# Recommender tower on one core: gathered features laid out by feature instead of by sample

## The chip, the core and the metric

The kernel runs on one core of a Trainium2 chip. The core has TensorE (matmul; its weight loads are listed apart as PEld), VectorE (DVE), ScalarE (ACT), GpSimd (POOL) and SyncE (SP), which issue their own instruction streams and meet through semaphores. SBUF and PSUM have 128 partitions. The metric is the device time of one execution in microseconds (us); lower is better.

## What is computed

For each of 2048 samples, 26 embedding rows of 128 numbers are looked up and put beside one dense row. All 351 pairs of these 27 vectors are multiplied (a Gram matrix), the products and the dense row go through three layers:

```python
e = jnp.stack([tbl_0[ids[:, 0]], ..., tbl_25[ids[:, 25]]], axis=1)      # 2048 x 26 x 128
combined = jnp.concatenate([e, r_dense_x[:, None, :]], axis=1)          # 2048 x 27 x 128
interact = jnp.einsum('bfd,bgd->bfg', combined, combined)
z = interact[:, _TRIU_I, _TRIU_J]                                       # 351 pairs
h = jnp.concatenate([z, r_dense_x], axis=1)
h = jnp.maximum(h @ W_top1 + b_top1, 0.0)                               # 479 -> 512
h = jnp.maximum(h @ W_top2 + b_top2, 0.0)                               # 512 -> 256
y = h @ W_top3                                                          # 256 -> 1
```

## The kernel before

The 2048 samples are 16 tiles of 128 (`P`), taken as 8 superblocks of two tiles (`SB` = 256 samples, t = 0 and 1). Superblock 0 and the last one are written out; the six between run in a loop of two.

Twenty of the 26 features are gathered. GpSimd issues one indirect DMA per feature and tile (line 274, 20 per tile, 320 in all), which brings 128 rows into `rows[:, t, slot, :]`. There is one row buffer for each t. Before it refills one, GpSimd waits until the last group of that tile of the superblock before was drained, and for the row numbers (`gather_ids`), which SyncE loads after the same drain (lines 248 to 250). The other six features come from tables of 1000 rows that lie in SBUF: VectorE builds one-hot columns (line 671), TensorE multiplies them with the table in two halves (line 320) into `lookp`.

TensorE transposes the gathered rows in six groups of up to four features (line 341) into two PSUM banks in turn, so that the 128 numbers of a vector stand on the partitions. ScalarE drains each group into `features` (`drain_rows`, lines 525 to 536, through the helper on line 523), and each lookup likewise (`drain_lookup`, lines 551 to 555).

`features` holds two superblocks by parity, 256 samples of 32 words each (27 features and five zeros): sample by sample. Within a tile the samples stand in an order of their own: sample 32 j + q stands at place 4 q + j. The numbers of the rows for the lookups are brought into that order once (line 628).

The Gram stage (`gram`, lines 352 to 367) does one small product for each sample, 128x32 times 128x27, in four column tiles j of TensorE, so that four neighbouring places of `features` go to four column tiles. The 128 products of a tile are 256 matmul instructions in the profile, since each of these fp32 products is two. ScalarE copies the two PSUM tiles to `grams`, VectorE transposes them in 32x32 blocks (line 682) and packs the upper triangle into `z` (line 691), TensorE transposes `z` (line 349), and the layers follow one superblock later (lines 381, 394, 404, 413).

At the start `features` also serves as a landing place for the tables, the ids and a weight, before the first features are written. The order on each engine is written out by hand in `superblock`; nothing is planned by a cost model.

Of the kernel before, what the change touches and what calls it, by code (L numbers as in the profile page):

```python
# [21 lines left out]
def dlrm_tower(nc, dense, ids, tables, w1, b1, w2, b2, w3, out):  # L22
    fp32, f32r = mybir.dt.float32, mybir.dt.float32r
# [4 lines left out]
    P = 128  # L28
    B, D = dense.shape
    NF = len(tables)  # L30
    F = NF + 1
    FP = 32

    TILES = B // P
    SUPER = TILES // 2
    SB = 2 * P
# [5 lines left out]
    QUADS = P // 4  # L42
# [3 lines left out]
    LOOKUPS = [[1, 2], [5, 7], [8], [10]]  # L46
# [8 lines left out]
    NG, NO = len(GATHERED), len(ONEHOT)  # L55
# [9 lines left out]
    QG = QUADS // GP  # L65
# [44 lines left out]
    with ctx:  # L110
        def sb(name, shape, dt):
            return ctx.enter_context(nc.sbuf_tensor(name, shape, dt))

        def pb(name, shape, dt):
            return ctx.enter_context(nc.psum_tensor(name, shape, dt))

        def sem(name):
            return ctx.enter_context(nc.semaphore(name))

        gather_ids = sb("gather_ids", [P, 2, NF], i32)  # L120
        ids_rows = sb("ids_rows", [P, SB], fp16)
# [5 lines left out]
        ids_all = sb("ids_all", [P, NL, 2, SB], fp16)  # L127
        onehot = sb("onehot", [RP, HOTS, CH, SB], f32r)
        rows = sb("rows", [P, 2, NG + 1, D], fp32)
        features = sb("features", [P, 2, SB, FP], fp32)  # L130


        raw = features[:, 1].rearrange("p c f -> p (c f)")
        table_raw = raw[0:RP, 0:NO * CH * D].rearrange("p (o k d) -> p o k d", o=NO, k=CH)
        w1z_raw = raw[0:ZK, NO * CH * D:NO * CH * D + ZC * N1].rearrange("p (c n) -> p c n", c=ZC)
        raw_words = features[:, 0].rearrange("p c f -> p (c f)")
        ids_raw = raw_words[:, 0:TILES * NF].bitcast(i32).rearrange("p (t f) -> p t f", t=TILES)
        ids_half = raw_words[:, TILES * NF:TILES * NF + SB // 2].bitcast(fp16).rearrange("p (t k) -> p t k", t=2)[:, :, 0:SUPER * NO]
        denseT = sb("denseT", [P, 2, SB], fp32)
# [16 lines left out]
        fillp = [pb(f"fillp{i}", [P, 512], fp32) for i in range(2)]  # L156
# [3 lines left out]
        idsp = mlpp[0:SUPER * NO, 0, 0:P].bitcast(fp16)  # L160
# [16 lines left out]
        ids_ready = sem("ids_ready")  # L177
# [5 lines left out]
        pads_zeroed = sem("pads_zeroed")  # L183
# [19 lines left out]
        def wait_filled(eng, s, name):  # L203
            bank, count = fill_of(s, name)
            eng.wait_ge(bank_filled[bank], count)
            return bank

        def wait_drained(eng, s, name):
            bank, count = fill_of(s, name)
            eng.wait_ge(bank_drained[bank], count)  # L210

        def run_of(fs):
            return slice(fs[0], fs[-1] + 1, fs[1] - fs[0] if len(fs) > 1 else 1)
# [74 lines left out]
        def _(pe):  # L288
# [63 lines left out]
            def gram(s, parity, t):  # L352

                for name in ROWT[t][-2:]:
                    wait_drained(pe, s, name)
                pe.wait_ge(lookup_drained, s * NL + NL)
                for g in range(GP):

                    if g == 0 and not (isinstance(s, int) and s == 0 and t == 0):
                        pe.wait_ge(gram_drained, (s * 2 + t) * GP)  # L360
                    for q in range(QG):
                        at = t * P + 4 * (g * QG + q)
                        for j in range(4):
                            last = pe.matmul(gramp[g][32 * j:32 * j + 32, q * F:(q + 1) * F],  # L364
                                             features[:, parity, at + j, :], features[:, parity, at + j, 0:F],
                                             start=True, stop=True)
                    last.then_inc(gram_filled, 1)

# [52 lines left out]
            def superblock(s, parity):  # L421
# [26 lines left out]
                if ahead:  # L448
                    ids_fill(s, s + 1, 1)
                gram(s, parity, 0)  # L450
                if not ahead:
                    rows_fill(s, 1, 0)
                    rows_fill(s, 1, 1)
                    layer2(s - 1, 0)
                    rows_fill(s, 1, 2)
                    z_fill(s, s, 0)
                    for g in (3, 4, 5):
                        rows_fill(s, 1, g)
                    gram(s, parity, 1)
                    layer2(s - 1, 1)  # L460
                    layer3(s - 1)
                    z_fill(SUPER, s, 1)
                    next_layer1(s - 1)

                    layer1_dense(parity, 0)
                    layer1_dense(parity, 1)
                    for n in range(N1 // P):
                        layer1(SUPER, n)
                    layer2(s, 0)
                    layer2(s, 1)  # L470
                    layer3(s)
                    return
# [17 lines left out]
                if mlp:  # L490
                    layer3(s - 1)
                gram(s, parity, 1)
                if mlp:
                    next_layer1(s - 1)
# [26 lines left out]
        def _(act):  # L521
            def copy(o, i):
                return act.activation(o, i, ACT.Copy)  # L523

            def drain_rows(s, parity, t, g):
                bank = wait_filled(act, s, ("rows", t, g))
                dst = features[:, parity, t * P:(t + 1) * P, :].rearrange("d (q j) f -> d f j q", j=4)
                src = fillp[bank][:, :].rearrange("d (f j q) -> d f j q", j=4, q=QUADS)
                fs = GROUPS[g]
                if NF in fs:  # L530
                    copy(dst[:, run_of(fs)], src[:, 0:len(fs)])
                    at = fs.index(NF) * P
                    last = copy(denseT[:, parity, t * P:(t + 1) * P], fillp[bank][:, at:at + P])
                else:
                    last = copy(dst[:, run_of(fs)], src[:, 0:len(fs)])
                last.then_inc(bank_drained[bank], 1)
# [13 lines left out]

            def drain_lookup(s, parity, g):
                act.wait_ge(looked_up, s * NO + AT[g] + len(LOOKUPS[g]))
                dst = features[:, parity, :, :].rearrange("d c f -> d f c")[:, run_of(LOOKUPS[g])]
                n = len(LOOKUPS[g])
                copy(dst, lookp[:, 0:n * SB].rearrange("d (f c) -> d f c", f=n)).then_inc(lookup_drained, 1)

# [26 lines left out]
            def superblock(s, parity):  # L583
                mlp = not (isinstance(s, int) and s == 0)
                ahead = not (isinstance(s, int) and s == SUPER - 1)
                for g in range(3):
                    drain_rows(s, parity, 0, g)
                if mlp:
                    high_z(s, 1)
                for g in (3, 4, 5):  # L590
                    drain_rows(s, parity, 0, g)
# [29 lines left out]
                if ahead:  # L621
# [3 lines left out]
            act.wait_ge(ids_transposed, 1)  # L625

            act.wait_ge(ids_rows_zeroed, 1)
            copy(ids_rows[0:SUPER * NO, :].rearrange("k (t q j) -> k t j q", j=4, q=QUADS),
                 idsp.rearrange("k (t j q) -> k t j q", j=4, q=QUADS)).then_inc(ids_ready, 1)
            for k in range(NO):  # L630

                if k in AT:
# [22 lines left out]
        def _(dve):  # L655
            def build(it, s, k):

                g = max(x for x in range(NL) if AT[x] <= k)
                j = k - AT[g]
                if j == 0:
                    wait_drained(dve, it, ("ids", g))

                if k >= HOTS:
                    dve.wait_ge(looked_up, s * NO + k - HOTS + 1)
                elif k == 0 and not (isinstance(s, int) and s == 0):
                    dve.wait_ge(looked_up, s * NO)
                for c in range(CH):  # L670
                    last = dve.tensor_scalar(onehot[:, k % HOTS, c, :], ids_all[0:RP, g, j, :],  # L671
                                             float(c), None, ALU.is_equal)
                last.then_inc(onehot_built, 1)
# [33 lines left out]
            def superblock(s):  # L707
                mlp = not (isinstance(s, int) and s == 0)
                ahead = not (isinstance(s, int) and s == SUPER - 1)
                if mlp:  # L710
                    low_z(s, s * 2, 1)
                if ahead:
                    for k in range(3):
                        build(s, s + 1, k)
                pack(s, 0)
                if ahead:
                    build(s, s + 1, 3)
                    build(s, s + 1, 4)
                low_z(s, s * 2 + 1, 0)
                if ahead:  # L720
                    build(s, s + 1, 5)
                if mlp and ahead:
                    y_copy(s - 1)
                pack(s, 1)
                if not ahead:
                    y_copy(s - 1)
# [14 lines left out]
            for k in range(NO):  # L741
                split(k)
                build(-1, 0, k)
            dve.memset(features[:, 0, :, F:FP], 0.0).then_inc(pads_zeroed, 1)
            dve.wait_ge(w1z_hi_ready, 1)
            dve.tensor_tensor(w1z_lo[:, :, :], w1z_raw, w1z_hi[:, :, :], ALU.subtract).then_inc(w1z_lo_ready, 1)

            dve.wait_ge(lo_ready, NO)
            dve.wait_ge(w1z_lo_ready, 1)
            dve.memset(features[:, 1, :, F:FP], 0.0).then_inc(pads_zeroed, 1)  # L750
            superblock(0)
            with dve.Fori(0, SUPER // 2 - 1) as i:
                superblock(i * 2 + 1)
# [28 lines left out]
```

## Time and profile before

| | before |
|---|---|
| median of three runs | 458.86 us (453.96 to 461.74) |
| the profiled execution | 455.52 us, of it span 453.7 us |
| TensorE busy, weight loads busy | 327.3 us (72%), 293.9 us (65%) |
| ScalarE busy | 181.7 us (40%) |
| VectorE busy | 159.4 us (35%) |
| GpSimd busy | 323.8 us (71%) |
| granted TensorE clock, mean | 0.875 |

Busy time is that of instructions on the engine. "Idle" is the engine's time just before an instruction, and the name behind it is what ended that idle time; "issue" is idle time in which the engine waited for nothing that the profile shows. The chain of work that ended last is followed back from the last instruction. Matmuls are pipelined, so the time of a single one is longer than its share of the stream.

### The profile page before, as it was taken

How to read it: one execution, taken by the hardware profiler on the slowest of the kernel's cores; microseconds unless marked ns; L12 is line 12 of the kernel's file. 1: busy time of each engine (PE TensorE's matmuls, PEld its weight loads, DVE VectorE, ACT ScalarE, POOL GpSimd, SP SyncE). 2: the span in 40 equal slices, each digit the busy share in tenths (PEclk: the TensorE clock that was granted, in tenths of full speed). 3: DMA queues.
4: the chain of work that ended last, by engine and by line, in shares of the span. 5: the costliest groups of instructions: out<-in, count | busy, mean ns of one | idle time of the engine just before them, and what ended most of it. 6: DMA issues, size and time to landing. Idle time of an engine off the chain costs nothing.

```text
span 453.7 us, 13877 instructions
## 1 busy us (share of the span) xinstructions
PE 327.3 (72%) x5842; PEld 293.9 (65%) x5842; DVE 159.4 (35%) x857; ACT 181.7 (40%) x281; POOL 323.8 (71%) x327
## 2 busy tenths in 40 slices
PE   1402778799866897678866897569956897765677
PEld 0402757688765897578766787468855896654466
DVE  0652557238120660237120751118220480202030
ACT  3223254573524345443514353342714436332422
POOL 6877867777777777777777777777777777777400
PEclk9965989999958999799958998689978899788879
DMA  5563111221221212121211212121121212112100
GB/s 122 184 193 105 37 45 51 64 62 44 60 58 54 58 53 62 55 62 48 60 55 52 62 48 62 55 62 48 52 62 53 62 48 60 54 53 56 36 4 1
DMA packets 18080, 27.92 MB, mean 62 GB/s; under 512 B 8987, under 2 KB 11675, under 8 KB 18024
## 3 DMA queue, kind: packets, MB, share of 16 engines
q0 software_dynamic: 10240, 20.99, 16.4%
q1 hardware_dynamic: 7784, 6.07, 4.8%
q8 instruction: 49, 0.80, 0.7%
q14 instruction: 7, 0.06, 0.0%
HBM read 27.03 MB, written 0.01 MB: 60 GB/s over the span
## 4 chain that ended last, share of the span: by engine, by line
POOL 56%; issue 20%; PE 9%; DMA 7%; ACT 4%; SPq 3%; POOLq 1%; ACTq 0%; DVE 0%
POOL rows L274 56%; DMA features<-in_W_top 6%; PE lookp L320 4%; ACT features L523 3%; SPq L233 2%; PE gramp L364 2%; PE mlpp L404 1%; PE mlpp L394 1%; DMA rows<-in_tbl,gather_ids 1%; PE mlpp L413 0%; PE mlpp L381 0%; PE fillp L341 0%; ACT w1z_hi L523 0%; ACT h L572 0%; POOLq L110 0%
## 5 line engine op out<-in xcount | busy, mean ns | idle before, releaser
L274 POOL DMA_INDIRECT rows<-in_tbl,gather_ids x320 | 323.0, 1009 | 101.2 <-issue 96.6
L671 DVE TENSOR_SCALAR onehot<-ids_all 125x256 fp32r<-125x256 f16 x384 | 87.3, 301 | 74.2 <-ACT ids_all L548 63.6
L523 ACT ACTIVATE features<-fillp 128x512 f32<-128x512 f32 (+1 forms) x96 | 85.4, 956 | 61.8 <-PE fillp L341 61.6
L341 PE MATMUL fillp<-ident,rows 128*128 128x128 f32 x336 | 60.0, 312 | 47.3 <-DMA rows<-in_tbl,gather_ids 42.8
L320 PE MATMUL lookp<-onehot,table_hi 125*128 125x256 f32 x384 | 63.9, 313 | 26.0 <-ACT features L523 24.3
L364 PE MATMUL gramp<-features 128*32 128x27 f32 x4096 | 58.4, 204 | 32.1 <-issue 26.3
L341 PEld LDWEIGHTS fillp<-ident,rows 128*128 128x128 f32 x336 | 43.9, 159 | 57.9 <-issue 35.8
L364 PEld LDWEIGHTS gramp<-features 128*32 128x32 f32 x4096 | 49.9, 119 | 41.5 <-issue 37.5
L320 PEld LDWEIGHTS lookp<-onehot,table_hi 125*128 125x128 f32 x384 | 55.3, 213 | 29.0 <-issue 25.4
L320 PE MATMUL lookp<-onehot,table_lo 125*128 125x256 f32 x384 | 58.8, 300 | 0.0
L523 ACT ACTIVATE features<-lookp 128x512 f32<-128x512 f32 (+1 forms) x32 | 26.7, 833 | 74.7 <-PE lookp L320 74.7
L320 PEld LDWEIGHTS lookp<-onehot,table_lo 125*128 125x128 f32 x384 | 54.1, 208 | 0.0
L682 DVE STREAM_TRANSPOSE gramsT<-grams 128x864 f32<-128x864 f32 x16 | 17.2, 1076 | 85.0 <-ACT grams L523 85.0
L523 ACT ACTIVATE grams<-gramp 128x432 f32<-128x432 f32 x32 | 17.0, 532 | 69.2 <-PE gramp L364 67.0
L691 DVE COPY z<-gramsT 128x26 f32<-128x26 f32 (+25 forms) x416 | 34.0, 190 | 1.7 <-DVE gramsT L682 0.2
L404 PE MATMUL mlpp<-h,w_sb 128*128 128x256 f32 x128 | 32.7, 401 | 0.1
L394 PE MATMUL mlpp<-zT_hi,w1z_hi 117*128 117x256 f32 x96 | 31.2, 325 | 0.0
L699 DVE TENSOR_TENSOR zT_lo<-fillp,zT_hi 117x384 fp32r<-117x384 f32 x16 | 8.9, 557 | 59.6 <-ACT zT_hi L523 59.6
L394 PE MATMUL mlpp<-zT_hi,w1z_lo 117*128 117x256 f32 x96 | 29.1, 303 | 0.0
L394 PE MATMUL mlpp<-zT_lo,w1z_hi 117*128 117x256 f32 x96 | 29.0, 302 | 0.0
L404 PEld LDWEIGHTS mlpp<-h,w_sb 128*128 128x128 f32 x128 | 24.7, 203 | 3.6 <-ACT h L565 0.5
L381 PE MATMUL mlpp<-denseT,w1d 128*128 128x256 f32 x64 | 22.1, 484 | 0.0
(36 smaller groups left out, 197.4 us busy)
## 6 DMA issues: line engine op xcount, KB each, us to landing
rows<-in_tbl,gather_ids POOLq DMA_INDIRECT x320, 2.5
features<-in_tbl SPq DMA_DIRECT2D x6, 500.0 KB
rows<-in_r_dense_x SPq DMA_DIRECT2D x16, 64.0 KB, 2.0
features<-in_W_top SPq DMA_DIRECT2D x1, 702.0 KB
w_sb<-in_W_top SPq DMA_DIRECT2D x1, 512.0 KB, 10.3
gather_ids<-in_ids SPq DMA_DIRECT2D x16, 13.0 KB
w1d<-in_W_top SPq DMA_DIRECT2D x1, 256.0 KB, 11.0
features<-in_ids SPq DMA_DIRECT2D x1, 208.0 KB, 2.5
```

Source lines behind the costliest of these rows:

```text
L233: sp.dma_start(table_raw[:, k], tables[f].rearrange("(p k) d -> p k d", k=CH)).then_inc(table_loaded[k], 16)
L274: pool.indirect_dma_start(rows[:, t, SLOTS.index(f), :], None, tables[f], bass.IndirectOffsetOnAxis(ap=gather_ids[:, t, f:f + 1], axis=0)) ...
L320: last = pe.matmul(lookp[:, j * SB:(j + 1) * SB], table[:, k, c, :], onehot[:, k % HOTS, c, :], start=(half == 0 and c == 0), stop=(half = ...
L341: last = pe.transpose(fillp[bank][:, j * D:(j + 1) * D], rows[:, t, slot + j, :], ident[:, :])
L364: last = pe.matmul(gramp[g][32 * j:32 * j + 32, q * F:(q + 1) * F], features[:, parity, at + j, :], features[:, parity, at + j, 0:F], star ...
L381: pe.matmul(units(n), w1d[:, n * P:(n + 1) * P], denseT[:, parity, :], start=(n % 2 == 0), stop=False, skip_group_check=True)
L394: last = pe.matmul(units(n), w[:, c, n * P:(n + 1) * P], zT[:, c, :], start=False, stop=(c == ZC - 1 and w is w1z_lo), skip_group_check=True)
L404: last = pe.matmul(units(n), w2_sb[:, c, n * P:(n + 1) * P], h1[:, c, :], start=(c == 0), stop=(c == N1 // P - 1))
L523: return act.activation(o, i, ACT.Copy)
L671: last = dve.tensor_scalar(onehot[:, k % HOTS, c, :], ids_all[0:RP, g, j, :], float(c), None, ALU.is_equal)
L682: dve.transpose(gramsT[:, :, :].rearrange("p g f -> p (g f)"), grams[:, :, :].rearrange("p g q -> p (g q)")).then_inc(gram_turned, 1)
L691: last = dve.tensor_copy(z[:, t, at:at + n], gramsT[:, i, i + 1:F])
```

## The change

`features` is laid out feature by feature: for each of 32 features the 256 samples of a superblock stand in a row, in natural order. The Gram matmuls read a sample's 32 (or 27) words in steps of 256 words; sample q + 32 j goes to column tile j as before. The drains write a run of 128 or 256 words for each feature. The one-time copy of the row numbers keeps the natural order. The zeros of the five pad features are written as one run for each partition. The landing places at the start keep their addresses, with the names of the two axes swapped. No instruction is added, removed or moved on any engine; the shapes of ScalarE's drains and of two memsets differ, and the Gram operands' steps.

```diff
-        features = sb("features", [P, 2, SB, FP], fp32)
+        features = sb("features", [P, 2, FP, SB], fp32)
...
-                        at = t * P + 4 * (g * QG + q)
+                        at = t * P + g * QG + q
                         for j in range(4):
                             last = pe.matmul(gramp[g][32 * j:32 * j + 32, q * F:(q + 1) * F],
-                                             features[:, parity, at + j, :], features[:, parity, at + j, 0:F],
+                                             features[:, parity, :, at + QUADS * j], features[:, parity, 0:F, at + QUADS * j],
                                              start=True, stop=True)
...
-                dst = features[:, parity, t * P:(t + 1) * P, :].rearrange("d (q j) f -> d f j q", j=4)
-                src = fillp[bank][:, :].rearrange("d (f j q) -> d f j q", j=4, q=QUADS)
+                dst = features[:, parity, :, t * P:(t + 1) * P]
+                src = fillp[bank][:, :].rearrange("d (f p) -> d f p", p=P)
...
-                dst = features[:, parity, :, :].rearrange("d c f -> d f c")[:, run_of(LOOKUPS[g])]
+                dst = features[:, parity, run_of(LOOKUPS[g]), :]
...
-            copy(ids_rows[0:SUPER * NO, :].rearrange("k (t q j) -> k t j q", j=4, q=QUADS),
-                 idsp.rearrange("k (t j q) -> k t j q", j=4, q=QUADS)).then_inc(ids_ready, 1)
+            copy(ids_rows[0:SUPER * NO, :], idsp).then_inc(ids_ready, 1)
...
-            dve.memset(features[:, 0, :, F:FP], 0.0).then_inc(pads_zeroed, 1)
+            dve.memset(features[:, 0, F:FP, :], 0.0).then_inc(pads_zeroed, 1)
...
-            dve.memset(features[:, 1, :, F:FP], 0.0).then_inc(pads_zeroed, 1)
+            dve.memset(features[:, 1, F:FP, :], 0.0).then_inc(pads_zeroed, 1)
```

## Rows read from the trace of the kernel before

**Rows 1.** The page's chain that ended last: shares by engine.
```profile
POOL 56%; issue 20%; PE 9%; DMA 7%; ACT 4%; SPq 3%; POOLq 1%; ACTq 0%; DVE 0%
```

**Rows 2.** Groups by line and form: busy us, mean ns | idle before, releasers. Gathers.
```profile
L274 POOL DMA_INDIRECT rows<-in_tbl,gather_ids x320 | 323.0, 1009 | 101.2 <-issue 96.6 <-DMA gather_ids<-in_ids 4.3 <-ACT denseT L523 0.3
```

**Rows 3.** Waits: engine, line, waited for: us in total, times, longest us.
```profile
POOL rows L274 <- issue: 96.6, 317, 0.3
...
PE fillp L341 <- DMA rows<-in_tbl,gather_ids: 42.8, 16, 4.5
...
ACT table_hi L523 <- DMA features<-in_tbl: 21.3, 6, 4.6
...
POOL rows L274 <- DMA gather_ids<-in_ids: 4.3, 2, 2.6
...
POOL rows L274 <- ACT denseT L523: 0.3, 1, 0.3
```

**Rows 4.** Timeline of the head: start us, us, engine, line, work [idle before <-releaser].
```profile
3.31 1.20 POOL L274 DMA_INDIRECT rows<-in_tbl,gather_ids  x1 [1.68 <-DMA gather_ids<-in_ids]
...
48.65 1.02 ACT L523 ACTIVATE features<-lookp 128x512 f32<-128x512 f32 x1 [6.15 <-PE lookp L320]
...
52.01 0.60 ACT L523 ACTIVATE features<-lookp 128x256 f32<-128x256 f32 x1 [2.33 <-PE lookp L320]
...
55.46 4.13 ACT L523 ACTIVATE features<-fillp 128x512 f32<-128x512 f32 x5
...
57.41 0.66 PE L341 MATMUL fillp<-ident,rows 128*128 128x128 f32 x4 [0.22 <-ACT features L523]
...
60.40 0.30 ACT L523 ACTIVATE denseT<-fillp 128x128 f32<-128x128 f32 x1
...
60.88 0.36 SPq L223 DMA_DIRECT2D gather_ids<-in_ids  x1
...
63.64 3.42 POOL L274 DMA_INDIRECT rows<-in_tbl,gather_ids  x1 [2.58 <-DMA gather_ids<-in_ids]
```

**Rows 5.** Groups by line and form: ScalarE's drains and two copies that write runs.
```profile
L523 ACT ACTIVATE features<-fillp 128x512 f32<-128x512 f32 x64 | 63.0, 1070 | 31.6 <-PE fillp L341 31.6
...
L523 ACT ACTIVATE grams<-gramp 128x432 f32<-128x432 f32 x32 | 17.0, 532 | 69.2 <-PE gramp L364 67.0 <-issue 2.2
L523 ACT ACTIVATE features<-lookp 128x512 f32<-128x512 f32 x16 | 16.9, 1059 | 51.8 <-PE lookp L320 51.8
...
L523 ACT ACTIVATE features<-fillp 128x384 f32<-128x384 f32 x16 | 13.4, 838 | 8.5 <-PE fillp L341 8.3
...
L523 ACT ACTIVATE features<-fillp 128x256 f32<-128x256 f32 x16 | 9.9, 619 | 21.7 <-PE fillp L341 21.7
L523 ACT ACTIVATE features<-lookp 128x256 f32<-128x256 f32 x16 | 9.7, 607 | 22.9 <-PE lookp L320 22.9
...
L523 ACT ACTIVATE zT_hi<-fillp 117x384 fp32r<-117x384 f32 x16 | 7.9, 493 | 3.6 <-PE fillp L349 3.0
```

**Rows 6.** The same view: the Gram matmuls, a memset of the pads, the copy of row numbers.
```profile
L364 PE MATMUL gramp<-features 128*32 128x27 f32 x4096 | 58.4, 204 | 32.1 <-issue 26.3 <-ACT denseT L523 1.9 <-ACT features L523 1.2
...
L744 DVE MEMSET features<- 128x1280 f32 x1 | 1.1, 1125 | 0.2 <-issue 0.2
...
L523 ACT ACTIVATE ids_rows<-mlpp 48x256 f16<-48x256 f16 x1 | 0.7, 730 | 0.0
```

**Rows 7.** Timeline of the tail: the last gather, ScalarE, TensorE.
```profile
424.86 0.94 POOL L274 DMA_INDIRECT rows<-in_tbl,gather_ids  x1 [0.30 <-issue]
...
427.86 1.24 ACT L523 ACTIVATE features<-fillp 128x256 f32<-128x256 f32 x2 [1.87 <-PE fillp L341]
428.90 0.30 ACT L523 ACTIVATE denseT<-fillp 128x128 f32<-128x128 f32 x1
...
429.30 2.20 PE L364 MATMUL gramp<-features 128*32 128x27 f32 x146 [1.15 <-ACT features L523]
433.19 1.71 PE L364 MATMUL gramp<-features 128*32 128x27 f32 x110 [1.69 <-issue]
```

**Rows 8.** Timeline, weight loads: an unbroken Gram stretch, and a layer 3.
```profile
200.43 1.41 PEld L364 LDWEIGHTS gramp<-features 128*32 128x32 f32 x124 [0.21 <-issue]
...
222.33 0.97 PEld L413 LDWEIGHTS mlpp<-w_sb,h 128*128 128x128 f32 x8
```

More of the change, by code:

```diff
@@ L129, in dlrm_tower @@
         rows = sb("rows", [P, 2, NG + 1, D], fp32)
-        features = sb("features", [P, 2, SB, FP], fp32)
-        raw = features[:, 1].rearrange("p c f -> p (c f)")
+        features = sb("features", [P, 2, FP, SB], fp32)
+        raw = features[:, 1].rearrange("p f c -> p (f c)")
         table_raw = raw[0:RP, 0:NO * CH * D].rearrange("p (o k d) -> p o k d", o=NO, k=CH)
         w1z_raw = raw[0:ZK, NO * CH * D:NO * CH * D + ZC * N1].rearrange("p (c n) -> p c n", c=ZC)
-        raw_words = features[:, 0].rearrange("p c f -> p (c f)")
+        raw_words = features[:, 0].rearrange("p f c -> p (f c)")
         ids_raw = raw_words[:, 0:TILES * NF].bitcast(i32).rearrange("p (t f) -> p t f", t=TILES)
```

## The prediction

> **What bounds the kernel now.** I read the chain of work that ended last first. GpSimd holds 56% of the span and the 20% called "issue" are the pauses between its gathers [rows 1]. The groups by line and form say why: 320 gathers of 1009 ns each, 323.0 us busy, 96.6 us of "issue" idle in front of them, together 419.6 us of a span of 453.7 [rows 2]. The list of waits shows that GpSimd waited for anything else in three places only: 4.3 us in two waits for row numbers and 0.3 us in one wait for a drain [rows 3]. So from 3.3 us, where the first gather begins [rows 4], to 425.8 us, where the last ends [rows 7], the kernel is a queue of gathers. TensorE is 72% busy, but it is the one that waits for the gathers: 42.8 us in 16 waits, one per tile of 128 samples, 42.8 / 16 = 2.7 us each [rows 3]. These 2.7 us are the cover in which TensorE may become slower per tile without delaying the gathers. The cover is thin: GpSimd has two row buffers and takes 419.6 / 16 = 26.2 us per tile, and TensorE must finish with a buffer at that pace. Two stretches lie outside the queue: one stall in the head, where GpSimd waits 2.58 us for row numbers whose load SyncE starts only after ScalarE drained the dense rows at 60.7 us [rows 4], and the tail after the last gather, 453.7 - 425.8 = 27.9 us, where TensorE, ScalarE and VectorE hand one tile through [rows 7].
>
> **What the change does.** No engine gets another instruction, order or semaphore: the 343 rows of TensorE's program are the same word for word, and in ScalarE's and VectorE's only shapes differ. What changes is which side walks in steps. Before, a drain writes one feature of successive samples, 512 B apart (lookups 128 B), and the Gram matmul reads 32 neighbouring words. After, a drain writes runs of 128 or 256 words, and each Gram matmul and each weight load reads words 1024 B apart.
>
> **Drains, gain.** In the rows by form a drain in steps of 512 elements takes 1070 ns from the row fills and 1059 ns from the lookups, one of 256 elements 619 and 607 ns, and one of 384 elements 838 [rows 5]. That is (1070 - 619) / 256 = 1.76 ns per element. Copies of the same engine that write runs are cheaper: zT_hi, 384 elements, 493 ns; grams, 432 elements, 532 ns, so (532 - 493) / 48 = 0.81 ns per element, although grams reads PSUM in steps [rows 5]. So a step in SBUF costs this engine 1.76 - 0.81 = 0.95 ns per element. New drains: 532 + 80 x 0.81 = 597 ns for 512 elements, 493 for 384, 493 - 128 x 0.81 = 389 for 256. Per tile that is 4 x 0.47 + 0.34 + 0.23 = 2.5 us for rows and, with 16 lookup drains of each size in the whole run, 0.46 + 0.22 = 0.7 us for lookups. In all 3.2 x 16 = 51 us of ScalarE's 181.7 us. Nearly all of it lies beside GpSimd's queue and is worth nothing there, since the queue never waits for a drain but once for 0.3 us. It counts in two places.
> Head: between 48.65 us and the dense drain ScalarE is the link that TensorE waits for [rows 4]. Three lookup drains shrink by 0.42 + 0.21 + 0.23, the one row drain of 384 by 0.34, and the five others run in one piece of 4.13 us where their own times make 4 x 1.07 + 0.62 = 4.90, so they overlap by 0.77; the new ones make 4 x 0.60 + 0.39 - 0.77 = 2.0 us, 2.1 less. Together 3.3 us, or less where TensorE's transposes, 0.66 us for a fill of four, become the link. The stall that this can remove is 2.58 us. I take 2.5 us; below stand 0 (another load is late) and above 2.6.
> Tail: the last two drains before the Gram matmuls, 1.24 us together [rows 7], become 0.78: 0.45 us.
>
> **Small edits.** The two memsets of the pad features (1125 ns each) and the copy of the numbers of rows (730 ns) now write runs [rows 6]. They lie in the head before the stall; ScalarE next waits 21.3 us in all for the tables' loads there [rows 3], and GpSimd is amid its first 40 gathers. I cost them at nothing. If that cover were gone, they are worth at most 1 us together.
>
> **Gram matmuls, price.** No row shows TensorE reading SBUF in steps, so I bound it. Now 4096 matmuls (each of the 2048 products is two instructions) hold 58.4 us, 14.3 ns each, so 3.7 us per tile, with 32.1 us idle ahead of them, 26.3 of it "issue" and not data [rows 6]. Below: nothing. Above: each word read in steps costs the 0.95 ns that it costs ScalarE to write one; 32 words of the load are 30 ns, the 27 moving words 26 ns. If load and moving words wait for one another and no two of the four column tiles overlap, that is 56 ns x 256 = 14.3 us per tile. If the two streams overlap, which they do today in the rows, and tiles do not, 30.4 x 256 = 7.8 us. If the four column tiles pay at the same time, 30.4 / 4 = 7.6 ns per matmul, 1.9 us per tile. Today's rows speak for the last: a weight load of 128 words in layer 3 goes at 0.97 us for 8, 0.95 ns per word, by which 32 words take 30 ns; but in one unbroken stretch 124 Gram loads took 1.41 us, 11.4 ns each [rows 8]. So two to three loads are under way at once, each with its own stream. I take 1.9 us.
> In the steady part this lies under the 2.7 us wait for gathered rows of each tile, so it costs nothing there; what is late next is only that wait, which shrinks to about 0.8 us. A part may also vanish in the 26.3 / 16 = 1.6 us of "issue" idle per tile. In the tail nothing covers it: +1.9 us.
> The Trainium skill, "SBUF — State Buffer", section on Door 1 (the port swizzle), says that accesses which stay in one 16-byte line run at full rate and each that goes to a new line pays, so that fp32 may step by up to four words for nothing. The drains' 1.76 against 0.81 ns agree. The rule makes no difference between writer and reader, so by it every Gram read would pay, and the sum would be that of the first rival or worse; by the overlap seen in the rows it is the sum below.
>
> **Sum.** Against the profiled execution's own 455.5 us: -2.5 (head) -0.45 (tail drains) +1.9 (tail Gram) + 0 (steady) = 454.5. The median of the runs before, 458.9, lies 3.3 us above that execution, with runs from 454.0 to 461.7, so I add half of that distance: **456 us**. A measurement of this kernel tells about 2%, 9 us, from no change.
>
> **Rivals.**
> First, slower: the column tiles' reads queue behind one another. The price is 7.8 us per tile; 2.7 are covered, 5.1 are not, and GpSimd then waits for buffers. Over 14 tiles between head and tail 71 us, in the tail 7.8: 455.5 + 71 + 7.8 - 2.9 = 531 us. For it: 1024 B between words means that no read shares anything with the one before, and both streams of all four tiles do so at once. Against it: the overlap in [rows 8]. It decides from 14 x (x - 2.7) + x = 9.2 + 2.9, that is x = 3.3 us per tile or 13 ns per matmul; if the "issue" idle gives its 1.6 us as cover too, from 19 ns.
> Second, much slower: loads and moving words also wait for one another, 14.3 us per tile: 455.5 + 14 x 11.6 + 14.3 - 2.9 = 629 us. Against it: loads and matmuls lie on top of one another in every stretch now.
> Third, reading in steps is free: 455.5 - 2.95 = 452.6, still within 2%. For it: no row shows TensorE held up by any read of SBUF, and the copy grams reads PSUM in steps at no cost.
> Fourth, faster by over 2%: the drains' 51 us would have to be on the path. If 0.5 us per tile of it were, 452.6 - 8 = 445 us. Against it: the list of waits gives GpSimd 0.3 us behind a drain in the whole run [rows 3].
>
> **How the numbers follow.** Price shared by the tiles (or a little more, up to the point of decision): 0.42, 450 to 463 us. Free: 0.15. Queued: 0.25, some 475 to 560 by how much overlaps. Both streams: 0.14. Faster: 0.04. So within 2% 0.57, slower 0.39, faster 0.04. The range from 448 to 540 leaves out the second rival, the fourth and the upper end of the first, about 2 in 10. The likeliest case's own range is 450 to 463.
>
> **What would show it.** The drains: 512 elements at about 600 ns, 384 at 490, 256 at 390. The head: no wait of GpSimd for row numbers near 63 us, the second pair of tiles begins near 61. The Gram line: about 22 ns per matmul, 90 us busy; TensorE's wait for gathered rows falls from 42.8 us to some 12, but is still there in each tile, and GpSimd still has no wait for buffers. If instead the Gram line is busy for over 110 us, that wait is gone and GpSimd shows new waits for a drain, the first rival holds; the prediction is wrong most of all if the cost of a stepped read on TensorE is not shared by the column tiles.

## Result and profile after

The changed kernel takes 523.88 us in the median of four runs (520.64 to 526.38), the kernel before 457.73 beside it: 1.147 times, 95% interval 1.136 to 1.158. It is slower by 14.7%; the profiled execution has a span of 524.6 us against 453.7. Some executions of any of these kernels are slower by themselves, so ratios with an interval are of the faster executions alone, while medians are of all.

Groups of the changed kernel by line and form, in the columns of [rows 2, 5, 6] (one line fewer stands above these helpers, so L670 is the one-hot build that was L671):
```profile
L274 POOL DMA_INDIRECT rows<-in_tbl,gather_ids x320 | 394.5, 1233 | 99.1 <-issue 96.9 <-DMA gather_ids<-in_ids 1.9 <-ACT denseT L523 0.3
L670 DVE TENSOR_SCALAR onehot<-ids_all 125x256 fp32r<-125x256 f16 x384 | 121.2, 528 | 70.7 <-ACT ids_all L548 63.9 <-PE lookp L320 6.6
L364 PE MATMUL gramp<-features 128*32 128x27 f32 x4096 | 114.8, 282 | 1.6 <-issue 0.8 <-ACT features L523 0.8
...
L565 ACT ACTIVATE h<-mlpp,b_sb 128x256 f32<-128x256 f32 x32 | 37.0, 1403 | 14.3 <-PE mlpp L394 14.3
L523 ACT ACTIVATE features<-fillp 128x512 f32<-128x512 f32 x64 | 36.8, 597 | 70.4 <-PE fillp L341 70.1
...
L523 ACT ACTIVATE features<-fillp 128x384 f32<-128x384 f32 x16 | 7.9, 491 | 15.3 <-PE fillp L341 15.3
...
L523 ACT ACTIVATE features<-fillp 128x256 f32<-128x256 f32 x16 | 6.1, 384 | 54.4 <-PE fillp L341 54.4
```
GpSimd's 320 gathers went from 323.0 us [rows 2] to 394.5, by 71.5 us. The span grew by 70.9. So the whole loss sits inside the gathers, and not in waits for buffers: GpSimd still waits for a drain once, 0.3 us. Its list of waits beside TensorE's, as in [rows 3]:
```profile
POOL rows L274 <- issue: 96.9, 318, 0.3
...
PE fillp L341 <- DMA rows<-in_tbl,gather_ids: 89.7, 32, 4.5
```
TensorE waits longer for gathered rows than before, 89.7 us against 42.8. It is less of a bound now, although its Gram line is busy for 114.8 us instead of 58.4. A lower clock is not the cause: it was granted in full (1.00) in both stretches below, 200 to 206 us before and 228 to 240 us after.

The timeline shows where a gather grows. First the kernel before, at one Gram stage of a superblock's first tile (it runs on TensorE from 200.4 us): VectorE builds one-hot columns beside it, and the gathers pass in 1.0 us each.
```profile
200.07 5.43 DVE L671 TENSOR_SCALAR onehot<-ids_all 125x256 fp32r<-125x256 f16 x24 [7.56 <-ACT ids_all L548]
200.31 0.84 ACT L565 ACTIVATE h<-mlpp,b_sb 128x256 f32<-128x256 f32 x2 [0.37 <-PE mlpp L394]
...
201.29 1.03 POOL L274 DMA_INDIRECT rows<-in_tbl,gather_ids  x1 [0.30 <-issue]
...
202.63 1.02 POOL L274 DMA_INDIRECT rows<-in_tbl,gather_ids  x1 [0.30 <-issue]
```
The same place in the changed kernel:
```profile
228.63 10.45 DVE L670 TENSOR_SCALAR onehot<-ids_all 125x256 fp32r<-125x256 f16 x24 [10.69 <-ACT ids_all L548]
...
228.87 4.55 ACT L565 ACTIVATE h<-mlpp,b_sb 128x256 f32<-128x256 f32 x2 [0.37 <-PE mlpp L394]
228.95 10.25 POOL L274 DMA_INDIRECT rows<-in_tbl,gather_ids  x1 [0.30 <-issue]
...
229.00 7.12 PE L364 MATMUL gramp<-features 128*32 128x27 f32 x256
...
239.50 0.94 POOL L274 DMA_INDIRECT rows<-in_tbl,gather_ids  x1 [0.30 <-issue]
```
Everything beside the Gram stage stretches: two activations of ScalarE from 0.84 to 4.55 us, 24 builds from 5.43 to 10.45. One gather takes 10.25 us and ends at 239.20, 0.12 us after VectorE's burst (228.63 + 10.45 = 239.08). There are seven such gathers, one per superblock but the last, from 8.2 to 11.0 us and 70.9 us together: four end 0.12 us after VectorE's burst, two 0.82 us after it, and one inside its burst, 0.12 us after one of the builds. Six later ones take about 3.7 us beside the next burst. In a superblock's second tile VectorE has nothing to build beside the Gram stage, and the gathers pass:
```profile
261.50 7.16 PE L364 MATMUL gramp<-features 128*32 128x27 f32 x256
...
263.58 0.96 POOL L274 DMA_INDIRECT rows<-in_tbl,gather_ids  x1 [0.30 <-issue]
264.84 1.00 POOL L274 DMA_INDIRECT rows<-in_tbl,gather_ids  x1 [0.30 <-issue]
```
The theory put to the test (A in the expectations): TensorE's stepped reads keep part of SBUF so busy that VectorE's and ScalarE's accesses crawl, and GpSimd cannot issue its gather until VectorE's burst is over. Its main rival (B) was the prediction's first one, a TensorE that is too slow. Five of the kernels below multiply other words than the task asks for, with the same number of instructions and of words; only their times are of use.

### The profile page after: what moved, and what is told of

Same layout as the page of the kernel before. It is cut to its first block, busy times and chain, and to the rows that moved or that the text cites. A ratio compares the mean times of both kernels' runs of the same rounds, so it can differ in the third digit from the quotient of the medians.

```text
span 524.6 us, 13877 instructions
## 1 busy us (share of the span) xinstructions
PE 390.7 (74%) x5842; PEld 367.6 (70%) x5842; DVE 192.2 (37%) x857; ACT 170.5 (32%) x281; POOL 395.3 (75%) x327
## 4 chain that ended last, share of the span: by engine, by line
POOL 59%; issue 19%; PE 8%; DMA 6%; DVE 3%; SPq 2%; ACT 2%; POOLq 1%; ACTq 0%
POOL rows L274 59%; DMA features<-in_W_top 5%; PE lookp L320 3%; DVE onehot L670 2%; SPq L233 2%; PE gramp L364 1%; PE fillp L341 1%; PE mlpp L404 1%; ACT features L523 1%; PE mlpp L394 1%; DMA rows<-in_tbl,gather_ids 0%; DVE z L690 0%; PE mlpp L413 0%; POOLq L110 0%; PE mlpp L381 0%
## 5 line engine op out<-in xcount | busy, mean ns | idle before, releaser
L274 POOL DMA_INDIRECT rows<-in_tbl,gather_ids x320 | 394.5, 1233 | 99.1 <-issue 96.9
L670 DVE TENSOR_SCALAR onehot<-ids_all 125x256 fp32r<-125x256 f16 x384 | 121.2, 528 | 70.7 <-ACT ids_all L548 63.9
L341 PE MATMUL fillp<-ident,rows 128*128 128x128 f32 x336 | 62.9, 328 | 91.2 <-DMA rows<-in_tbl,gather_ids 89.7
L341 PEld LDWEIGHTS fillp<-ident,rows 128*128 128x128 f32 x336 | 46.8, 168 | 100.5 <-issue 78.3
L364 PE MATMUL gramp<-features 128*32 128x27 f32 x4096 | 114.8, 282 | 1.6 <-issue 0.8
L364 PEld LDWEIGHTS gramp<-features 128*32 128x32 f32 x4096 | 113.1, 232 | 3.9 <-ACT features L523 2.2
L523 ACT ACTIVATE features<-fillp 128x512 f32<-128x512 f32 (+1 forms) x96 | 50.8, 544 | 140.2 <-PE fillp L341 139.8
L565 ACT ACTIVATE h<-mlpp,b_sb 128x256 f32<-128x256 f32 x32 | 37.0, 1403 | 14.3 <-PE mlpp L394 14.3
L523 ACT ACTIVATE features<-lookp 128x512 f32<-128x512 f32 (+1 forms) x32 | 15.9, 497 | 69.1 <-PE lookp L320 69.1
L548 ACT ACTIVATE ids_all<-fillp,minus_row 128x512 f16<-128x512 f32 (+1 forms) x32 | 30.8, 998 | 11.5 <-PE fillp L302 11.5
```

Of the source, the lines that this page charges most:

```text
L274: pool.indirect_dma_start(rows[:, t, SLOTS.index(f), :], None, tables[f], bass.IndirectOffsetOnAxis(ap=gather_ids[:, t, f:f + 1], axis=0)) ...
L341: last = pe.transpose(fillp[bank][:, j * D:(j + 1) * D], rows[:, t, slot + j, :], ident[:, :])
L548: act.activation(ids_all[:, g].rearrange("p j c -> p (j c)")[:, 0:n], fillp[bank][:, 0:n], ACT.Identity, bias=minus_row[:, :]).then_inc(ba ...
L565: last = act.activation(h1[:, n, :], mlpp[:, half, n % 2 * SB:(n % 2 + 1) * SB], ACT.Relu, bias=b1_sb[:, n:n + 1])
```

## The experiments

**One half of the change at a time.** First the drains, with Gram operands from neighbouring words:
```diff
-   at = t * P + g * QG + q
+   row = g * QG + q
...
-   features[:, parity, :, at + QUADS * j], features[:, parity, 0:F, at + QUADS * j],
+   features[:, parity, row, t * P + FP * j:t * P + FP * j + FP],
+   features[:, parity, row, t * P + FP * j:t * P + FP * j + F],
```


> The changed kernel, but each Gram matmul reads 32 and 27 neighbouring words of features instead of words 1024 B apart (other words than the reference wants, the same count). So only the drains of the change are left. Theory A (TensorE's stepped reads slow every other access to SBUF; VectorE's one-hot builds beside the Gram stage stretch, and GpSimd's gather is held until VectorE's burst ends): no gather over 2.5 us past the head, one-hot builds near 290 ns, 450 to 456 us. Theory B (the time went into TensorE's longer Gram stage): also about 455. Theory C (the new place of features in SBUF or the drains' runs disturb GpSimd): stays at 515 to 525.

Measured: 453.24 us, 0.995 of before (0.990 to 0.999), so theory C falls. Then the reads alone, in the kernel before:
```diff
-   at = t * P + 4 * (g * QG + q)
+   at = 4 * (g * QG + q)
+   words = features[:, parity, t * P:(t + 1) * P, :].rearrange("p c f -> p (c f)").rearrange("p (i w) -> p i w", w=P)
...
-   features[:, parity, at + j, :], features[:, parity, at + j, 0:F],
+   words[:, :, at + j], words[:, 0:F, at + j],
```


> The kernel before, with its drains and its layout, but each Gram matmul reads its 32 and 27 words 512 B apart (other words than the reference wants). So only the stepped reads are there. Theory A: seven gathers of about 10 us, one for each Gram stage that VectorE builds beside, one-hot builds of 1 to 3 us there, 520 to 530 us in all. Theory B: Gram stages near 7.2 us and 455 to 460 us if TensorE's 2.7 us of cover hold. Theory C: no change, 455.

Measured: 525.32 us (518.58 to 527.16). Its gathers and its builds, by line and form:
```profile
L274 POOL DMA_INDIRECT rows<-in_tbl,gather_ids x320 | 392.2, 1226 | 99.0 <-issue 96.9 <-DMA gather_ids<-in_ids 2.1
...
L672 DVE TENSOR_SCALAR onehot<-ids_all 125x256 fp32r<-125x256 f16 x384 | 119.8, 473 | 76.3 <-ACT ids_all L549 61.4 <-PE lookp L320 9.7 <-issue 5.1
```
The reads make the whole loss, in either layout, and a step of 512 B does what one of 1024 B does. The drains are worth half a per cent.

**VectorE out of the way.**
```diff
+                    dve.wait_ge(gram_filled, s * (2 * GP) + GP)
                     for k in range(3):
                         build(s, s + 1, k)
```


> The changed kernel, but VectorE waits for the end of the first tile's Gram stage before its first three one-hot builds of each superblock, so that nothing of VectorE's runs beside the stepped reads. Theory A: the gathers of 10 us are gone, builds near 290 ns again, Gram stages still near 7.2 us; 456 to 466 us (TensorE waits about 2.5 us for the first build, which its cover takes). Theory B: TensorE becomes later by 2 to 3 us per superblock, 525 to 545 us. Theory D (TensorE's stepped reads hold GpSimd directly, VectorE is only slowed beside it): one gather per Gram stage is still held for about 7 us, 500 to 525 us.

Measured: 464.78 us, 1.019 of before (1.008 to 1.029). By line and form, gathers and Gram:
```profile
L274 POOL DMA_INDIRECT rows<-in_tbl,gather_ids x320 | 334.3, 1045 | 100.1 <-issue 94.5 <-DMA gather_ids<-in_ids 3.5 <-ACT denseT L523 1.5
L364 PE MATMUL gramp<-features 128*32 128x27 f32 x4096 | 115.0, 281 | 1.8 <-ACT features L523 0.8 <-issue 0.8
```
The Gram stages are as slow as in the changed kernel, yet 59 of 66 us are back. B falls, and so does the idea (D) that TensorE holds GpSimd directly. ScalarE is not the link either: its larger drains of row numbers (line 548) still take 1119 ns on average here, against 686 before.

**VectorE with pauses.** It builds beside the Gram stage again, but waits for each result:
```diff
+        breath = sem("breath")
...
                     last = dve.tensor_scalar(onehot[:, k % HOTS, c, :], ids_all[0:RP, g, j, :],
                                              float(c), None, ALU.is_equal)
+                    if c < CH - 1:
+                        last.then_inc(breath, 1)
+                        dve.wait_ge(breath, (s * NO + k) * (CH - 1) + c + 1)
                 last.then_inc(onehot_built, 1)
+                dve.wait_ge(onehot_built, s * NO + k + 1)
```


> The changed kernel, but VectorE waits after each one-hot instruction for its own result before it starts the next one, so that its bursts have gaps. If GpSimd's gather is held because VectorE's instructions follow one another without a gap, the gathers of 10 us shrink to about the length of one build (1 to 3 us) and the time falls to 455 to 480 us, with builds and Gram stages as slow as in the changed kernel. If the gather is held by the slowed access itself as long as both run: still seven gathers of 8 to 11 us, 515 to 535 us.

Measured: 465.46 us, 1.018 (0.998 to 1.037, two runs). Timeline at one Gram stage, GpSimd and then VectorE:
```profile
202.10 1.70 POOL L275 DMA_INDIRECT rows<-in_tbl,gather_ids  x1 [0.30 <-issue]
204.11 1.55 POOL L275 DMA_INDIRECT rows<-in_tbl,gather_ids  x1 [0.30 <-issue]
205.97 2.03 POOL L275 DMA_INDIRECT rows<-in_tbl,gather_ids  x1 [0.30 <-issue]
...
201.12 13.17 DVE L671 TENSOR_SCALAR onehot<-ids_all 125x256 fp32r<-125x256 f16 x24 [6.98 <-ACT ids_all L549]
```
VectorE's 24 builds are even slower, 13.17 us, but the gathers now pass between them, in 1.6 to 2.0 us. So there are two links: the stepped reads slow VectorE, and an unbroken burst of VectorE shuts GpSimd out. Either one cut brings the time back to about 2% above before.

**What makes the reads so heavy.** One stream stepped, the other one reading neighbours:


> The changed kernel, but the moving 27 words of each Gram matmul are neighbours (other words than the reference wants); only the weight load steps by 1024 B. If the words of one read falling on one part of SBUF is what costs, half the load on that part is left: Gram stages between 4.5 and 7 us, one-hot builds slowed less than in the changed kernel (0.5 to 1.5 us beside the Gram), 460 to 500 us. If the weight loads alone did it: 515 to 528 us, Gram 7.2 us. If the moving words alone did it: 452 to 457 us.

> The mirror image: the weight load reads 32 neighbours (other words than the reference wants), only the 27 moving words step by 1024 B. Both streams alike: 460 to 500 us, Gram stages 4.5 to 7 us. Weight loads alone to blame: 452 to 457 us. Moving words alone to blame: 515 to 528 us.

Measured: 467.86 us (1.023 of before, 1.000 to 1.046) and 462.46 us (1.011, 0.990 to 1.032): unclear at this size, but far from 524. Gram and builds, weights stepped and then moving words stepped:
```profile
L671 DVE TENSOR_SCALAR onehot<-ids_all 125x256 fp32r<-125x256 f16 x384 | 85.9, 299 | 72.7 <-ACT ids_all L549 62.1 <-PE lookp L320 10.7
L364 PE MATMUL gramp<-features 128*32 128x27 f32 x4096 | 83.4, 236 | 12.4 <-issue 10.6 <-ACT features L524 1.6
```
```profile
L364 PE MATMUL gramp<-features 128*32 128x27 f32 x4096 | 72.2, 250 | 17.2 <-issue 16.1 <-ACT features L524 0.8
```
One stream alone does not slow VectorE's builds (299 ns, as without steps); I had expected half the harm. Next both streams stepped, the moving ones 64 B beside the weights' words:
```diff
+   apart = t * P + (1 - g) * QG + q
-   features[:, parity, 0:F, at + QUADS * j],
+   features[:, parity, 0:F, apart + QUADS * j],
```


> The changed kernel, both operands still stepping by 1024 B, but the moving words are those of the sample 16 places away in the same block of 32 (so 64 B beside the weights' words; not the product that the reference wants). If weights and moving words slow everything only when both fall on the same part of SBUF and parts are 64 B wide or less: Gram stages near those with one stream stepped (5.3 to 5.8 us), no gather held, 453 to 470 us. If any two stepped streams saturate SBUF whatever their places: as the changed kernel, 515 to 528 us.

Measured: 466.76 and 474.46 us; the first of the two runs has builds of 300 ns and a Gram line busy for 81.7 us. So two stepped streams hurt VectorE where they fall on the same place, not by their number. Against the expectation, one gather is still held in six of the seven superblocks, for 3.2 to 4.4 us; with one stream stepped the longest is 4.4 us as well. So a gather can be held without slowed builds; slowed builds make the hold last 8 to 11 us.

**Another step.** The changed kernel as it is, with four unused words, and then one, behind each feature:
```diff
-   features = sb("features", [P, 2, FP, SB], fp32)
+   features = sb("features", [P, 2, FP, SB + 4], fp32)      # then SB + 1
-   dst = features[:, parity, run_of(LOOKUPS[g]), :]
+   dst = features[:, parity, run_of(LOOKUPS[g]), 0:SB]
```


> The changed kernel with four unused words behind each feature's 256 samples, so that the Gram matmuls step by 1040 B instead of 1024 B. Theory A with banks (the words of one read fall on one part of SBUF because the step is a power of two): Gram stages clearly under 7.2 us, builds under 1 us, 455 to 490 us. Theory A without banks (each word in a line of its own is what costs): no difference, 515 to 528 us, Gram stages 7.2 us.

> The changed kernel with one unused word behind each feature, a step of 1028 B. If SBUF's parts are told apart by 16-byte lines within some power of two, four successive words of a read still meet on one part and the 32 words spread over eight or nine: Gram stages between those at 1040 B (5.5 us) and at 1024 B (7.2 us), builds mildly slowed, 453 to 475 us. If any step off the power of two spreads them fully: as with 1040 B, 450 to 456 us. If the parts are much wider than a line: near 520 us, since 32 words then move by 128 B in all.

Measured: 453.29 us (0.995 of before, 0.990 to 1.001) and 451.51 us (0.987, 0.972 to 1.003). The groups at 1028 B:
```profile
L274 POOL DMA_INDIRECT rows<-in_tbl,gather_ids x320 | 321.6, 1005 | 99.0 <-issue 97.2 <-DMA gather_ids<-in_ids 1.8
L670 DVE TENSOR_SCALAR onehot<-ids_all 125x256 fp32r<-125x256 f16 x384 | 86.7, 299 | 84.1 <-ACT ids_all L548 75.1 <-PE lookp L320 9.0
L364 PE MATMUL gramp<-features 128*32 128x27 f32 x4096 | 73.5, 229 | 21.0 <-issue 20.0 <-ACT features L523 0.8
```
One word between the features removes the whole loss. Timed again, this kernel is not to be told from the one before:


> The changed kernel with one unused word behind each feature (step 1028 B), timed again in more rounds, as it was the fastest so far (451.5 us in two executions). Drains in runs and unhindered Gram reads: 449 to 455 us, 0.3 to 1.3% under the kernel before.

Measured: 456.15 us, 0.998 (0.994 to 1.003), slower than expected.

**Towards a version that beats both.** The row numbers loaded earlier:
```diff
-                    wait_drained(sp, s - 1, ROWT[t][-1])
+                    for part in range(len(PARTS)):
+                        sp.wait_ge(rows_gathered[t][part], (s - 1) * (16 * IN_PART[part]) + 16 * IN_PART[part])
                     load_ids(t, bass.ds(s * 2 + t, 1))
+                    wait_drained(sp, s - 1, ROWT[t][-1])
```


> As the one with a step of 1028 B, and SyncE loads the next row numbers as soon as the gathers that read the old ones have landed, not after the drain. The wait of GpSimd for row numbers near 59 to 61 us (1.8 us with the step of 1028 B) should go, since GpSimd then needs only the drain: 1.5 to 2 us less, 447 to 453 us. If the drain itself is then late, the wait moves to the drain and the time stays.

Measured: 451.53 us, 0.989 (0.984 to 0.995). Why is not shown. The wait of GpSimd for row numbers near 60 us, which the edit was for, is 2.46 us in one profile of the kernel without it and absent in the other, as it is with the edit. The 1.8 us that the expectation names is the wait before the very first gather, and it stays (1.7 us). And VectorE's pauses in the kernel with 1028 B, then in the kernel before:


> The step of 1028 B, and VectorE waits for its own result after each one-hot instruction. Gathers of over 2 us beside VectorE's bursts (seven of about 2.1 us, and 3 to 4 us in the head) should shrink to 1.0 to 1.3 us, 8 to 10 us of GpSimd's time in all: 442 to 450 us. If instead VectorE, now slower per build, makes TensorE late: 452 to 462 us.

> The kernel before, with VectorE waiting for its own result after each one-hot instruction. If a gather can be held by VectorE's unbroken bursts without any stepped read, the gathers of about 2.1 us (one in each superblock from the fourth on) go and 320 gathers take 311 to 316 us instead of 323: 444 to 451 us. If gathers are held only where stepped reads slow VectorE, nothing is gained: 453 to 462 us.

Measured: 443.07 us, 0.972 (0.967 to 0.977), and 446.92 us, 0.978 (0.974 to 0.983). Gathers of the one and the other:
```profile
L275 POOL DMA_INDIRECT rows<-in_tbl,gather_ids x320 | 313.8, 981 | 99.0 <-issue 96.9 <-DMA gather_ids<-in_ids 1.8 <-ACT denseT L524 0.3
```
```profile
L275 POOL DMA_INDIRECT rows<-in_tbl,gather_ids x320 | 311.0, 972 | 102.3 <-issue 96.3 <-DMA gather_ids<-in_ids 5.4 <-ACT denseT L524 0.6
```
The bursts cost gathers without any stepped read too: 323.0 - 311.0 = 12 us in the kernel before. Most of the fastest version's gain is from the pauses, and belongs to no layout.

## Why the prediction was wrong

- **The drains** were right: 597, 491 and 384 ns against a forecast of 597, 493 and 389. Alone they bring 0.5%, about the 2.95 us of head and tail. With the drains alone the second pair of tiles begins at 61.05 us, as forecast; but GpSimd still waits 2.58 us for row numbers before it, since its first gathers ended 2.6 us earlier too.
- **The Gram price** was mis-sized, and luck covered it. Busy time rose by (114.8 - 58.4) / 16 = 3.5 us per tile instead of 1.9: 28.0 ns per matmul instead of 22, and over the 110 us that the prediction gave as a sign of its first rival. But the idle time ahead of the Gram matmuls fell from 32.1 to 1.6 us, so that a tile takes only (114.8 + 1.6 - 58.4 - 32.1) / 16 = 1.6 us more. The prediction named this idle time as a possible cover and left it out of its sum.
- **The step that failed**: "In the steady part this lies under the 2.7 us wait for gathered rows of each tile, so it costs nothing there; what is late next is only that wait". I priced the stepped read only on the engine that does it. TensorE did stay under its cover: in the run without overlap it still waits 28.7 us for gathered rows. But the reads took SBUF from VectorE beside them, and through VectorE's burst from GpSimd, the engine that sets the time. The steady part, put at nothing, cost some 70 us, and the forecast fall of TensorE's wait from 42.8 to some 12 us came out as a rise to 89.7.
- **The first rival** gave 531 us, close by the number and wrong by the mechanism. GpSimd waits for no buffer, and the run without overlap, with the same slow Gram stages, is within 3% of before. Its own argument, that both streams of all four tiles step at once, was half of the truth: one stream alone leaves VectorE's builds at 299 ns.
- **The rule on 16-byte lines** (the Trainium skill, "SBUF — State Buffer", section on Door 1) took each new line to be the price. At 1028 and 1040 B every word still lies in a line of its own, and the Gram line is busy for 73 us, 15 more than before, not 56 more as in the changed kernel. So on TensorE here the new line can be at most the smaller part of the price, and where the words fall is the larger.
- The Trainium skill, "SBUF — State Buffer", section "A bandwidth-pool intuition that's wrong", says that GpSimd cannot write a DMA's descriptors until VectorE releases the port that the two share, and is blocked until about 115 ns after VectorE's end. The trace agrees in five of the seven long gathers, which end 0.12 us after a build, and not in the other two (0.82 us); that the builds are what holds this port is inferred from the holds. It bears on the sum only together with the slowed VectorE, and I did not bring the two together. What [rows 4] showed of it, a gather of 3.42 us in the head, I read past.

**Open**: why one burst lets gathers through and another shuts them out. The length of a build does not decide it. In the kernel before, the burst of 24 builds at 200.07 us lets them through: every sixth build there takes 0.40 us instead of 0.28, about one per gather. The next burst, eight builds of 0.28 us each, holds one:
```profile
208.68 1.70 DVE L671 TENSOR_SCALAR onehot<-ids_all 125x256 fp32r<-125x256 f16 x8
...
209.11 2.09 POOL L274 DMA_INDIRECT rows<-in_tbl,gather_ids  x1 [0.30 <-issue]
```
Nor did any run show the parts of SBUF; that words 512 or 1024 B apart share one is inferred from the steps that cost and those that don't.

## What to carry to other kernels

When a layout makes an engine read in steps, price it also on every engine that touches SBUF in the same microseconds, and look first at the one that sets the time. Be wary of steps such as 512 or 1024 B when two streams walk them together on one place: one word of padding took 70 us away here. And where GpSimd issues the DMAs that bound a kernel, long unbroken bursts of VectorE can be worth breaking up, even at the price of slower bursts, as in the two kernels here.

## What was not expected of the hardware

- TensorE's stepped reads stretched single builds of VectorE from about 0.28 us to between 0.85 and 2.5 us in the stage shown (3.5 us at most), and a pair of ScalarE's activations from 0.84 to 4.55 us.
- Two stepped streams on one place are far worse than one: 528 ns per build on average against 299.
- A pause after every VectorE instruction, which lengthens 24 builds, made the kernel before 2.2% faster.
